# First expert weight: fp16 split in the query stage by ScalarE and VectorE alone, instead of with GpSimd

**Profile.** The page is one execution under the profiler, slowest core; times in us unless marked ns, Lnnn a source line. Parts: engine busy times, 40 slices in busy tenths (PEclk is TensorE's granted clock), DMA queues, the critical chain, the costliest instruction groups (busy, mean ns, idle before and its releaser), DMA issues. The chain is left out here.

```text
span 510.5 us, 11950 instructions
## 1 busy us (share of the span) xinstructions
PE 399.6 (78%) x3348; PEld 282.2 (55%) x3348; DVE 284.1 (56%) x826; ACT 213.8 (42%) x421; POOL 229.1 (45%) x281
## 2 busy tenths in 40 slices
PE   6788546867749787863119999999999999999980
PEld 2344334645425454441118777777777777777750
DVE  2698858898844578987972433343333433333330
ACT  0576635766784857565502222222223222232220
POOL 0444438566423335440532455545555455554431
PEclk9898757888998978756557999999999999999995
DMA  5788840011074111260001223322232322332221
GB/s 191 252 258 280 314 181 1 2 41 41 23 233 178 53 62 62 72 228 0 0 19 34 44 44 45 51 53 44 42 52 44 54 42 44 53 51 47 33 26 17
DMA packets 22605, 42.23 MB, mean 83 GB/s; under 512 B 3393, under 2 KB 17090, under 8 KB 21410
## 3 DMA queue, kind: packets, MB, share of 16 engines
q1 hardware_dynamic: 12770, 23.01, 13.5%
q0 software_dynamic: 7488, 10.23, 12.4%
q10 hardware_dynamic: 2304, 8.39, 5.0%
HBM read 29.95 MB, written 9.57 MB: 77 GB/s over the span
## 5 line engine op out<-in xcount | busy, mean ns | idle before, releaser
L1310 DVE SCALAR_TENSOR_TENSOR x_sb<-bank,x_sb 128x512 f16<-128x512 f32 x78 | 54.0, 692 | 143.5 <-ACT x_sb L845 143.5
L635 PE MATMUL bank<-x_sb,w_sb 128*128 128x128 f16 x624 | 124.7, 223 | 0.0
L637 PE MATMUL bank<-x_sb,w_sb 128*128 128x128 f16 x624 | 124.7, 222 | 0.0
L636 PE MATMUL bank<-x_sb,w_sb 128*128 128x128 f16 x624 | 124.1, 222 | 0.0
L845 ACT ACTIVATE x_sb<-bank 128x512 f16<-128x512 f32 x78 | 46.6, 597 | 180.5 <-PE bank L637 180.5
L646 PE MATMUL bank<-w_sb,x_sb 128*128 x312 | 118.9, 382 | 0.2
L953 POOL DMA_INDIRECT out<-x_sb,row_sb x39 | 62.1, 1593 | 60.9 <-DVE x_sb L1320 54.9
L647 PE MATMUL bank<-w_sb,x_sb 128*128 x312 | 85.1, 273 | 0.0
L635 PEld LDWEIGHTS bank<-x_sb,w_sb 128*128 x624 | 61.6, 99 | 40.8 <-issue 7.1
L636 PEld LDWEIGHTS bank<-x_sb,w_sb 128*128 x624 | 61.7, 99 | 3.1
L637 PEld LDWEIGHTS bank<-x_sb,w_sb 128*128 x624 | 61.6, 99 | 1.1
(11 more groups left out here) (170 smaller groups left out, 748.9 us busy)
## 6 DMA issues: line engine op xcount, KB each, us to landing
w_sb<-in_w ACTq DMA_DIRECT2D x16, 512.0 KB, 4.6
w_sb<-in_w SPq DMA_DIRECT2D x8, 1024.0 KB, 7.0
x_sb<-in_ctxT SPq DMA_DIRECT2D x16, 128.0 KB, 3.5
w_sb<-in_xq SPq DMA_DIRECT2D x4, 512.0 KB, 5.1
x_sb<-in_xr SPq DMA_DIRECT2D x1, 2048.0 KB, 8.3
w_sb<-w_sb SPq DMA_DIRECT2D x16, 128.0 KB, 2.4
out<-wkv_sb SPq DMA_DIRECT2D x16, 128.0 KB, 1.7
x_rows<-vgb_sb SPq DMA_DIRECT2D x16, 128.0 KB, 1.8
```

The costliest lines, as they stand in the source:

```text
L635: nc.tensor.matmul(dst, w_hi, g_hi, start=(c == 0), stop=False)
L636: nc.tensor.matmul(dst, w_hi, g_lo, start=False, stop=False)
L637: last = nc.tensor.matmul(dst, w_lo, g_hi, start=False, stop=(c == DC - 1))
L1310: nc.vector.scalar_tensor_tensor(hT_sb[par][:, 1, a:b], hT_ps[par][half][:, :], 0.0, hT_sb[par][:, 0, a:b], ALU.max, ALU.subtract).then_in ...
```

**Starting point.**

| what | value |
|---|---|
| median of 3 runs | 514.62 us (513.75 to 514.91) |
| profiled execution | 512.35 us, span 510.5 us |
| TensorE (PE) busy | 399.6 us (78%) |
| VectorE (DVE) busy | 284.1 us (56%) |
| ScalarE (ACT) busy | 213.8 us (42%) |
| GpSimd (POOL) busy | 229.1 us (45%) |

**Task.**

```python
# x, ctx: (4, 512, 256), 16 heads
qh = split_heads(layernorm(layernorm(x) @ wq, gamma, beta))
kh = split_heads(layernorm(ctx @ wk, gamma, beta))
vh = split_heads(layernorm(ctx @ wv, gamma, beta))
q_prime = relu(qh) + 1e-6
k_prime = (relu(kh) + 1e-6) * mask
kv = einsum('bhnd,bhne->bhde', k_prime, vh * mask)
z = 1 / (einsum('bhnd,bhd->bhn', q_prime, k_prime.sum(-2)) + 1e-6)
att = einsum('bhnd,bhde,bhn->bhne', q_prime, kv, z).reshape(4, -1, 256)
x = x + layernorm(att @ dense_w + dense_b, gamma, beta)
xn = layernorm(x)
top_v, top_i = top_k(xn @ gate_w.T, 2)
combine = sum(one_hot(top_i, 8) * softmax(top_v))
for e in range(8):                       # w1: (8, 1024, 256), w2: (8, 256, 1024)
    out += combine[..., e, None] * (relu(xn @ w1[e].T) @ w2[e].T)
x = x + out
```

**Modification.** GpSimd no longer takes part in the conversion of `w1`. ScalarE makes the leading part of both halves with the scale applied, and VectorE makes the remainder of both halves. GpSimd keeps one addition per tile in this stage, and the count that a later wait on `scaled_done` expects is lowered by the eight signals that are gone.

```diff
-            def leading(k, half, count, scaled=False):
+            def leading(k, half, count):
                 a, b = half * HALF, (half + 1) * HALF
-                if scaled:
-                    plain(act, (scaled_done, (count + 1) // 2))
-                    nc.scalar.copy(split(k)[0][:, a:b], unit(k)[:, a:b]).then_inc(whi_done, 1)
-                else:
-                    plain(act, (wlo_done, count - half))
-                    nc.scalar.activation(split(k)[0][:, a:b], unit(k)[:, a:b], ACT.Copy,
-                                         scale=w_scale[:, col(k)]).then_inc(whi_done, 1)
+                plain(act, (wlo_done, count - half))
+                nc.scalar.activation(split(k)[0][:, a:b], unit(k)[:, a:b], ACT.Copy,
+                                     scale=w_scale[:, col(k)]).then_inc(whi_done, 1)
...
                 if live(i, 2 * E):
-                    leading((i - half) // 2, half, i, scaled=half == 1)
+                    leading((i - half) // 2, half, i)
...
-                act.wait_ge(scaled_done, E + i + 1)
+                act.wait_ge(scaled_done, i + 1)
...
                     nc.gpsimd.tensor_tensor(row, row, beta_sb[:, :], ALU.add).then_inc(xb_done, 1)
-                i, half = t - CONV2 + 1, (u - CONV2 + 1) % 2
-                if isinstance(i, int) and i == 0:
-                    pool.wait_ge(scale_done, 1)
-                if half == 0 and live(i, 2 * E):
-
-                    raw = unit(i // 2)[:, HALF:]
-                    nc.gpsimd.tensor_tensor(raw, raw, w_scale[:, col(i // 2)].to_broadcast([P, HALF]), ALU.mult).then_inc(scaled_done, 1)
-                i, half = t - CONV2 - 1, (u - CONV2 - 1) % 2
-                if half == 1 and live(i, 2 * E):
-
-                    k = (i - half) // 2
-                    plain(pool, (whi_done, i + 1))
-                    hi, lo = split(k)
-                    nc.gpsimd.tensor_tensor(lo[:, HALF:], unit(k)[:, HALF:], hi[:, HALF:], ALU.subtract).then_inc(wlo_done, 1)
...
                 i, half = t - CONV2 - 1, (u - CONV2 - 1) % 2
-                if half == 0 and live(i, 2 * E):
-                    rest((i - half) // 2, 0, HALF, i)
+                if live(i, 2 * E):
+                    rest((i - half) // 2, half * HALF, (half + 1) * HALF, i)
```

**After the run.** The kernel now needs 0.52% less time.

The changed kernel takes 511.48 us (median of 10 runs) where the kernel before takes 513.97 us (10 runs): a ratio of 0.9948, 95% interval 0.9936 to 0.9961. It is faster by 2.5 us, not by the 6 us that were forecast.

What follows compares the result with a forecast made beforehand. The kernel was taken as one chain of stages, with VectorE looking like the query stage's bound. Per pair, 2.31 - 1.28 = about 1.0 us less, over about six pairs about 6 us, from 513.97 to 508.5 us, range 505.0 to 512.0.

Steps and rivals of the forecast that it cites:

- The step that failed: Early query stage: GpSimd's beta additions run in one burst, disturbing VectorE a little more there, less later; taken as even.
- what VectorE was losing: Query stage: two large GpSimd operations hold up VectorE by 1.58 + 0.73 = 2.31 us per pair of steps.
- the new remainder: Query stage: VectorE takes over one more remainder in each pair of steps, costing it 1.28 us.
- six pairs: Full query stage: about six pairs are converted, each about 1.0 us shorter on VectorE, so about 6 us.
- the slow case: Query stage: ScalarE's leading half waits for VectorE's remainder; four full pairs grow 1.28 us each, about 519.7 us; slower 0.06.
- the gain passes on: After the query stage: DMA of heads and second-layer weights and ScalarE's squares start earlier; gain reaches the end almost in full.

**Why the prediction was wrong.**

**The main cause.** The direction was right, and 511.48 us lies near the upper end of the range of 505.0 to 512.0, but the gain was 2.5 us where about 6 were forecast. The change made GpSimd's 16 additions of beta run as one unbroken burst of 10.91 us at the head of the query stage, and VectorE stood still behind it: an operation on 128 x 8 elements took 11.25 us where it had taken 2.41. The first query statistics came 8.35 us later (82.97 instead of 74.62), and that ate most of the gain: the stage then took 8.6 us less than before (68.82 instead of 77.39), and so it ended only 0.22 us earlier. With the same change but the additions spread over the steps, that operation took 0.36 us and the kernel 504.40 us; with the burst alone put into the old kernel, it took 11.25 us and the kernel 518.21 us instead of 513.97.

**The step that failed** is the sentence that the additions would run in one burst early and disturb VectorE a little more there and less later, taken as even. The burst itself was foreseen; its price was put at nothing. In the old kernel the burst costs 518.21 - 513.97 = 4.2 us (3.1 to 6.1 by the interval of the ratio), which already includes what is saved in the steps where additions no longer come. In the changed kernel it costs 511.48 - 504.40 = 7.1 us against additions that are spread. The trace of the kernel before had the sign of it: three additions in a row, 2.07 us, held the same operation for 2.41 us. And the reason that there were only three, GpSimd's wait of 9.78 us for the scales of the conversion, was just what the change took away.

**Right in kind, too high for a pair: what VectorE was losing.** The forecast was that two large GpSimd operations in each pair of steps hold up VectorE by 2.31 us, that the new remainder costs 1.28, and that six pairs at about 1.0 us each give about 6 us. With the burst in both kernels, the conversion by ScalarE and VectorE alone took the time from 518.21 to 511.48 us, 6.7 us less. But that was not six times 1.0. A full pair of steps went from 8.82 to 7.30 us, and part of this came from the additions, which had left the steps: in the old kernel with the burst alone a full pair took 8.01 us. So the conversion shortened a full pair by 0.71 us, and by 0.58 (8.82 to 8.24) with the additions spread; the additions account for the other 0.8 to 0.9. These are pairs at the full granted clock (0.96 in the old kernel); one pair of the changed kernel, at 0.80, took 8.40 us. A third operation, the shift, had been held up as well (7.6 us in 16 of them, 2.4 after) and was left out of the sum, and still the pairs gained less than forecast. The total came near 6 partly by luck: in the two traces most of the difference lies in the first three pairs (29.24 us with the burst alone, 22.21 in the changed kernel), and why those gained so much stays open.

**Right: the slow case did not come.** The fear was that ScalarE's leading half, which must now wait for VectorE's remainder, would set the pace and add 1.28 us to each pair. The wait is there, 1.41 us in the pairs, but the pair still became shorter, because VectorE's steps had shrunk by more.

**Right: the gain passes on.** In the traced executions the query stage ended 7.1 us earlier with the additions spread than in the old kernel (144.87 against 152.01), and the span was 7.6 us shorter (502.9 against 510.5). By the medians the difference is 9.6 us (504.40 against 513.97), mostly because the traced execution of the old kernel took 512.35 us, 1.6 less than its median. In the traces of the old and the changed kernel the query stage ends 0.22 us apart and the spans differ by 1.5 us, so there most of the small gain arises behind that stage. Why was not tested.

**The sum by the measurements:** 513.97 + 4.24 (burst) - 6.73 (conversion) = 511.48 us. The forecast had 0 and -6. Both terms are differences of the same three times, so that they meet is no proof. Taken in the other order they are -9.57 (conversion, with the additions spread) and +7.08 (burst): the two do not simply add up, and either way the burst is far from 0.

The Trainium skill, "SBUF — State Buffer", section "Who interferes with whom", says that GpSimd shares a pair of ports with VectorE as an exclusive lock, which matters for a VectorE instruction in a 2-port mode or with two inputs from SBUF (the on-chip memory): whichever instruction starts first holds the pair to its end, and the other stands still. The trace agrees on the standing still (11.25 us for an operation that takes 0.36 us) and on the order: a cast on GpSimd ran from 66.16 to 66.68 us, the operation started at 66.34, and the additions followed the cast without a break. It adds that the wait was not for one instruction: the operation ended at 77.59 us, behind all 16 additions. No run here shows the ports themselves.

**What to carry to other kernels.**

When a wait is taken away with the work that it served, ask what else it held back: here GpSimd's wait for the scales had been pacing sixteen unrelated additions. Moving work off GpSimd can win back the stalls of VectorE beside it, and these stalls show as one operation with two durations (the same normalisation took 0.31 and 1.89 us). What stays on GpSimd should be spread or put where VectorE is not needed: spreading the additions brought the kernel from 511.48 to 504.40 us, and leaving them out altogether brought it to 498.67.

**What the runs showed of the hardware.**

GpSimd's 16 additions took 10.91 us, 0.68 us from one to the next, and VectorE did not get in between them once, in two different kernels (11.25 us each time). Where the additions came singly, it was often GpSimd that stood still: the addition at 107.38 us took 1.69 us instead of 0.72, while VectorE's remainder ran, and VectorE's next operation then took 0.74 us instead of 0.28.

The standstill also left TensorE without work for 13.57 us, where that wait had been 4.73 us in the old kernel. Busy time of the engines from 80 to 100 us (for PE, PEld, DVE, ACT and POOL in this order, then the granted clock, DMA share and GB/s), in the changed kernel and then with the additions spread:

```profile
80.00:100.00 20.00, 16.69 (x67) 12.10 (x67) 12.00 (x45) 14.43 (x31) 0.00 (x0) 0.72 0.00 1
```

```profile
80.00:100.00 20.00, 15.71 (x89) 11.73 (x88) 17.76 (x53) 15.77 (x35) 6.10 (x7) 0.99 0.02 4
```

The granted clock is 0.72 of full speed in the first and 0.99 in the second, but it was not the standstill that brought it down. In all five kernels the clock had fallen to 0.50 (1.2 GHz instead of 2.4) between 57 and 60 us, ahead of the burst, when TensorE was busy for 1.5 to 2.0 us of the 5 us from 55 to 60. It first rose again inside the query stage: at 82 to 83 us in the old kernel, at 80 to 81 with the additions spread, and at 91 to 92 in the changed kernel. The burst put that rise off by about as much as it put off the stage. What the lower clock costs was not measured by itself.
